# A graph-attention and expert block on one core: how many expert chunks stand ahead of the first edge exponentials, and how many between the exchanges of the second sort

## The chip, the cores and the metric

The kernel runs on one core of a Trainium2 chip. The time is that of the whole program on the device, in microseconds, as the median of several runs. A profile is one more execution of the same program; its span, from the first to the last instruction, is a little shorter than the time of that execution.

The engines are TensorE (PE: matrix products; PEld is its loading of the stationary operand), VectorE (DVE), ScalarE (ACT: function tables), GpSimd (POOL: here it does nothing but gathers and scatters with an index per row) and SyncE (SP: it starts DMAs and waits). Each runs its own instructions in its own program's order; semaphores join them.

## What is computed

```python
x = x + conv(layernorm(x))              # a 3x3 convolution with weights made per position
t = tokens(x)                           # 4 x 4096 tokens of 128
u = layernorm(t)
h = u @ W_gat                           # 4 heads x 4 experts
e = leaky_relu(a_src[src] + a_dst[dst]) # 524288 edges and a loop for each token
alpha = exp(e - max over dst) / sum over dst
agg = segment_sum(h[src] * alpha, dst) + b_gat
scores = mean over heads of layernorm(agg)
best two of 4 experts, weights by softmax
out = sum over experts e of g_e * (gelu(u @ W1[e] + b1[e]) @ W2[e] + b2[e])
t = t + out
```

There are 16384 tokens, and the edges' indices are drawn up to 32768: an edge with a destination out of range counts nowhere, and one with a source out of range reads the last token. The edges come in no order. The kernel sorts them by their destination, so that a sum over a destination's edges becomes a scan along a row.

## The kernel before

**Three parts.** First the convolution, in 32 chunks of 512 tokens. Then the edges and the experts, side by side. At the end the routing weights and the sum of the experts' outputs, chunk by chunk.

**The edges.** They are split in two lists of 262144. VectorE sorts a list as a bitonic network over 128 partitions of 2048 keys. Steps between keys of one partition are comparisons on VectorE (L1601, L1602, L1608). For steps between partitions the list is transposed: this is an *exchange*, 14 of them per list, numbered 0 to 13 for the first list and 14 to 27 for the second. TensorE transposes the list block by block into four banks of PSUM (L955), and ScalarE copies them back (`take_exchange`, L1125, L1130, L1133, semaphore `act_placed`). An even exchange is followed by a short merge on VectorE, an odd one by a long merge over the eleven bits within a partition, in which VectorE needs neither of the two; the next exchange starts when the first quarter of that merge is sorted.

The edges with both ends in range, nearly all in the first list, go through the attention scans, 16384 to a step; the second list gives the few that are left over, and counts. The scans run in 8 steps k of two halves u, on all engines in the order of `halves_of_steps`: two steps written out, a loop, five steps written out. Half (k, u) has:

- on GpSimd: 64 gathers of the source rows, `rows_of(u)` (L747, into `sb_rows_g`); after them for u = 0 the fetch of one row per partition that has to be corrected, `fetch_fix(k-1)`, and for u = 1 its store, `store_fix(k-1)` (L751);
- on VectorE: for u = 0 `chain_runs(k-1)`, which makes the index for that fetch (`fix_i`, L1888) early on and later waits for ScalarE's exponentials (L1902); for u = 1 `mend(k-1)`, which corrects the fetched row with exponentials by ScalarE (L1923) and thereby releases `store_fix`; then `edge_scans(k, u)`: scores from the gathered rows (L1833), their running maximum, the differences (L1860), then, with ScalarE's exponentials, products (L1862) and a scan (L1870), and last the source indices of the next step, `new_sources`, for which GpSimd's next gathers wait;
- on ScalarE: `chain_exponentials` (L1163) or `fix_exponentials` (L1167), and `edge_exponentials` (L1171 to L1177).

**The second list's sort** is put between these halves by `SORTED_BY`: exchanges 14 to 17 stand ahead of the scans of half (0, 1), 18 to 21 ahead of half (1, 0), 22 and 23 ahead of (1, 1), and 24 to 27 behind it, ahead of the loop. ScalarE and VectorE both follow that order; TensorE knows exchanges and experts only.

**The experts** take the 32 chunks of 512 tokens through all four experts. A chunk is 8 products into four banks of PSUM on TensorE (L966), a gelu for each on ScalarE (L1148), 4 x 8 products more (L976) and four copies of the result (L1156), then two stores (L1159). The banks of the first products are those of the exchanges, so chunks and exchanges take turns on TensorE: `for n in range(28): exchange(n); over_experts(pe, experts, n)`, and ScalarE the same. How many chunks stand behind which exchange is in one table, `EXPERT_CHUNKS` (L80): the key is the exchange, -1 stands for ahead of exchange 0. Ahead of the chunks behind exchange 13 both engines wait for the search over the first list (`search_over`). On ScalarE the chunks behind 13 stand directly ahead of the exponentials of half (0, 0):

```python
            def exchanges(first, end):
                for n in range(first, end):
                    take_exchange(n)
                    if n == EXCHANGES - 1:
                        act.wait_ge(search_over, 1)
                    over_experts(act, expert_copies, n)

            over_experts(act, expert_copies, -1)
            exchanges(0, EXCHANGES)
```

The halves come after this, and each calls `exchanges` ahead of its exponentials for the exchanges that `SORTED_BY` gives it.

`over_experts` writes an odd first or last chunk out and puts pairs into a loop, also a single pair.

Of the kernel before, what the change touches and what calls it, by code (L numbers as in the profile page):

```python
# [76 lines left out]
ROUNDS = -(-EDGES // WIN) + 1  # L77
KEYS_FROM = CHUNKS // 2 + 6
EXCHANGES = 2 * (LOG_E - LOG_C)
EXPERT_CHUNKS = {-1: 13, 13: 11, 15: 1, 17: 1, 19: 1, 21: 1, 23: 1, 25: 1, 27: 2}  # L80
SKIP = float(1 << 20)
TR, FA = True, False

# [6 lines left out]
def metaformer_block(nc, x, Wr, br, gamma, beta, mean, var, Ws, bs, Wi, bi,  # L90
# [3 lines left out]
    with ctx:  # L94
# [350 lines left out]
        def expert_chunks(n):  # L445

            first = sum(v for k, v in EXPERT_CHUNKS.items() if k < n)
            return first, first + EXPERT_CHUNKS.get(n, 0)

        assert sum(EXPERT_CHUNKS.values()) == PAIRS * CHUNKS  # L450

# [415 lines left out]
        def _(pe):  # L867
# [115 lines left out]
            for n in range(EXCHANGES * LISTS):  # L983
                exchange(n)
                if n == EXCHANGES - 1:
# [5 lines left out]
                    pe.wait_ge(search_over, 1)  # L991
                elif n in EXPERT_CHUNKS:
                    pe.wait_ge(act_placed, 4 * (n + 1))
# [1118 lines left out]
```

## Time and profile before

| | |
|---|---|
| median of 3 runs | 3064.05 us (3051.78 to 3066.08) |
| the profiled execution | 3066.25 us, span 3064.3 us |
| busy: TensorE products | 1025.3 us, 33% of the span |
| busy: VectorE | 1923.7 us, 63% |
| busy: ScalarE | 778.7 us, 25% |
| busy: GpSimd | 1373.9 us, 45% |

A busy share is a mean over stages that are bound by different engines. The convolution lasts until some 540 us, the first list's sort and search until 1194 us, with the first 13 expert chunks; the second list's sort stands between 1194 and 1766 us beside the first steps of the scans; the other steps run to about 2830 us, and the routing and the sum of the experts' outputs end the span. So the place of the change is read from the stretch between 1194 and 1800 us: which engine's wait ends last there, and what released it. In the rows below "idle" in brackets is the time that the engine stood still ahead of an instruction, and behind the arrow is what ended it; the issue of a DMA by ScalarE (ACTq) is not counted as busy and lies within its idle times.

### The profile page before, as it was taken

How to read it: one execution, taken by the hardware profiler on the slowest of the kernel's cores; microseconds unless marked ns; L12 is line 12 of the kernel's file. 1: busy time of each engine (PE TensorE's matmuls, PEld its weight loads, DVE VectorE, ACT ScalarE, POOL GpSimd, SP SyncE).
4: the chain of work that ended last, by engine and by line, in shares of the span. 5: the costliest groups of instructions: out<-in, count | busy, mean ns of one | idle time of the engine just before them, and what ended most of it. 6: DMA issues, size and time to landing. Idle time of an engine off the chain costs nothing.

```text
span 3064.3 us, 21930 instructions
## 1 busy us (share of the span) xinstructions
PE 1025.3 (33%) x4867; PEld 689.8 (23%) x4867; DVE 1923.7 (63%) x3770; ACT 778.7 (25%) x1570; POOL 1373.9 (45%) x1352
## 2 busy tenths in 40 slices
PE   6777775799311003996442610000000000000000
PEld 4445454466211002664331410000000000000000
DVE  5999899999999839957885932113502211201788
ACT  3555553344111001444332310000000000000344
POOL 0000000000000067777747667777776777763750
PEclk8776775899655556997666765555555555555555
DMA  2222327922000111222211131121311311102567
GB/s 57 65 72 69 79 68 278 312 72 82 18 0 0 9 24 33 76 88 53 53 32 36 27 68 23 19 20 31 28 23 17 43 18 19 21 7 84 169 209 228
DMA packets 246705, 201.88 MB, mean 66 GB/s; under 512 B 88922, under 2 KB 194904, under 8 KB 246105
## 3 DMA queue, kind: packets, MB, share of 16 engines
q1 hardware_dynamic: 173192, 113.95, 13.5%
q0 software_dynamic: 50112, 44.45, 8.1%
q10 hardware_dynamic: 23314, 42.60, 4.1%
q14 instruction: 65, 0.52, 0.1%
q8 instruction: 22, 0.36, 0.0%
HBM read 93.82 MB, written 107.07 MB: 66 GB/s over the span
## 4 chain that ended last, share of the span: by engine, by line
POOL 28%; DVE 22%; PE 19%; DVEq 12%; issue 12%; ACT 3%; DMA 3%; SPq 0%; ACTq 0%; POOLq 0%
POOL sb_rows_g L747 26%; PE bank L976 6%; DVE sb_xi L1601 6%; PE bank L966 6%; DVEq L1617 4%; DVE sb_xi L1608 2%; PE bank L892 2%; DVE sb_inv L1332 2%; DVE sb_hid_y L1461 2%; DVEq L1363 2%; DVEq L1353 1%; PE bank L955 1%; DVE sb_y_new L2069 1%; DVE sb_stats L1305 1%; PE bank L973 1%
## 5 line engine op out<-in xcount | busy, mean ns | idle before, releaser
L747 POOL DMA_INDIRECT sb_rows_g<-scr_node,sb_srcs x1024 | 1048.9, 1024 | 312.1 <-issue 312.1
L1608 DVE TENSOR_TENSOR sb_xi<-sb_xi 128x512 f32<-128x512 f32 (+2 forms) x852 | 427.0, 566 | 23.6 <-ACT sb_xi L1125 9.3
L1833 DVE TENSOR_TENSOR sb_score<-sb_rows_g,sb_df 128x256 f32<-128x256 f32 x16 | 10.9, 681 | 559.2 <-DMA sb_rows_g<-scr_node,sb_srcs 558.6
L747 POOL DMA_INDIRECT sb_hid_y<-scr_level,sb_row_at x8 | 8.2, 1028 | 577.8 <-DVE sb_row_at L1391 575.7
L966 PE MATMUL bank<-sb_tnT_in,sb_w 128*128 128x512 f32 x512 | 246.8, 636 | 56.5 <-DVE sb_sinks L1706 33.0
L976 PE MATMUL bank<-sb_w,sb_hid_y 128*128 128x128 f32 x2048 | 262.6, 281 | 0.0
L1601 DVE TENSOR_TENSOR sb_xi<-sb_xi 128x1024 f32<-128x1024 f32 (+2 forms) x258 | 243.3, 943 | 25.3 <-ACT sb_xi L1130 9.3
L976 PEld LDWEIGHTS bank<-sb_w,sb_hid_y 128*128 128x128 f32 x2048 | 238.2, 191 | 29.0 <-issue 29.0
L1602 DVE TENSOR_TENSOR sb_xi<-sb_xi 128x1024 f32<-128x1024 f32 (+2 forms) x258 | 243.8, 945 | 0.0
L955 PE MATMUL bank<-sb_ident,sb_xi 128*128 128x128 f32 x448 | 99.9, 411 | 395.0 <-DVE sb_xi L1602 211.5
L1148 ACT ACTIVATE sb_hid_y<-bank,sb_b1c 128x512 f32<-128x512 f32 x256 | 163.8, 691 | 245.3 <-issue 159.9
L742 POOL DMA_DIRECT2D scr_adst_at_starts<-sb_zeros x1 | 1.1, 1059 | 492.9 <-DMA sb_xi<-in_L_ffn_edge_index 492.9
L1171 ACT ACTIVATE sb_keep<-sb_drop 128x1280 f32<-128x1280 f32 x16 | 20.3, 1269 | 683.5 <-DVE sb_drop L1860 683.5
L1326 DVE TENSOR_TENSOR sb_prod<-sb_xi,sb_wv 128x1152 f32<-128x1152 f32 x128 | 172.7, 1349 | 23.2 <-ACT sb_xi L1031 18.5
L955 PEld LDWEIGHTS bank<-sb_ident,sb_xi 128*128 128x128 f32 x448 | 85.5, 216 | 407.7 <-DVE sb_xi L1602 215.9
L1332 DVE TENSOR_REDUCE sb_inv<-sb_prod 128x128 f32<-128x1152 f32 x128 | 172.0, 1344 | 5.4 <-issue 0.5
L747 POOL DMA_INDIRECT sb_agg<-scr_state,sb_posi x128 | 132.1, 1032 | 44.8 <-issue 38.7
L751 POOL DMA_INDIRECT scr_adst_at_starts<-sb_node,sb_posi x128 | 132.8, 1037 | 42.2 <-issue 42.2
L892 PE MATMUL bank<-sb_wi,sb_xnT 128*128 128x128 f32 x768 | 143.7, 333 | 0.0
L966 PEld LDWEIGHTS bank<-sb_tnT_in,sb_w 128*128 128x128 f32 x512 | 100.8, 205 | 181.7 <-issue 113.8
L1156 ACT ACTIVATE sb_y_new<-bank 128x512 f32<-128x512 f32 x128 | 76.4, 597 | 243.5 <-PE bank L976 243.5
L997 PE MATMUL bank<-sb_ident,sb_sinks 128*128 128x128 f32 x1 | 0.5, 476 | 388.4 <-DVE sb_sinks L1952 388.4
(318 smaller groups left out, 1908.6 us busy)
## 6 DMA issues: line engine op xcount, KB each, us to landing
scr_expert_out<-sb_y_new ACTq DMA_DIRECT2D x64, 512.0 KB, 3.8
sb_y_in<-scr_expert_out SPq DMA_DIRECT2D x32, 1024.0 KB, 6.7
scr_state<-sb_zeros POOLq DMA_DIRECT2D x6, 4096.0 KB, 53.9
sb_rows_g<-scr_node,sb_srcs POOLq DMA_INDIRECT x1024, 2.4
scr_state<-sb_state SPq DMA_DIRECT2D x16, 768.0 KB, 3.3
scr_tnT<-sb_tnT SPq DMA_DIRECT2D x34, 256.0 KB, 2.0
sb_tnT_in<-scr_tnT ACTq DMA_DIRECT2D x34, 256.0 KB, 2.6
sb_xa<-in_x SPq DMA_DIRECT2D x64, 128.0 KB, 2.5
```

The costliest lines, as they stand in the source:

```text
L747: pool.indirect_dma_start(to, None, table, bass.IndirectOffsetOnAxis(ap=index, axis=0), **kw).then_inc(s, 16)
L751: pool.indirect_dma_start(table, bass.IndirectOffsetOnAxis(ap=index, axis=0), of, None, bounds_check=bound, oob_is_err=False).then_inc(s, 16)
L892: last = pe.matmul(po[:, j * C:(j + 1) * C], xnT[:, u, r, 2 * j:2 * j + P], wi[:, :], start=FA, stop=j == 2)
L955: last = pe.transpose(bank[b][:, m * P:(m + 1) * P], src[:, (4 * b + m) * P:(4 * b + m + 1) * P], ident[:, :])
L966: pe.matmul(bank[n % 4][:, :], w1[:, e, a * P:(a + 1) * P], tnT_in[:, u], start=TR, stop=TR).then_inc(hid_psum, 1)
L976: last = pe.matmul(po[:, e * C:(e + 1) * C], hid[u][:, 2 * e + a, r * P:(r + 1) * P], w2[:, e, a], start=FA, stop=e == EXPERTS - 1 and a == 1)
L1148: act.activation(hid[v][:, n], bank[n % 4][:, :], ACT.Gelu, bias=b1c[:, n // 2, n % 2:n % 2 + 1]).then_inc(hid_ready, 1)
L1326: return dve.tensor_tensor(to.rearrange("p (g f k) -> p g f k", g=GROUPS, k=KK), patch.rearrange("p (g f k) -> p g f k", g=GROUPS, k=KK), ...
L1332: dve.tensor_reduce(inv[:, r], prod[:, r % 2 * TAPS:(r % 2 + 1) * TAPS].rearrange("p (o k) -> p o k", k=KK), AX.X, ALU.add)
L1601: dve.tensor_tensor(vb[:, :, 0], va[:, :, 0], va[:, :, 1], ALU.min)
L1602: last = dve.tensor_tensor(vb[:, :, 1], va[:, :, 0], va[:, :, 1], ALU.max)
L1608: last = dve.tensor_tensor(vb[:, :, d, :, c], va[:, :, d, :, 0], va[:, :, d, :, 1], ALU.min if c == d else ALU.max)
```

## The change

One line, the table of chunks. Behind exchange 13 there are 4 chunks where there were 11. The seven others stand behind exchanges of the second list: 2 for 1 behind 15, 17, 19, 21 and 25, and 3 for 1 behind 23. The 13 ahead of the first exchange and the 2 behind the last stay.

```diff
-EXPERT_CHUNKS = {-1: 13, 13: 11, 15: 1, 17: 1, 19: 1, 21: 1, 23: 1, 25: 1, 27: 2}
+EXPERT_CHUNKS = {-1: 13, 13: 4, 15: 2, 17: 2, 19: 2, 21: 2, 23: 3, 25: 2, 27: 2}
```

On ScalarE behind exchange 15, before (L1130 are the copies of exchange 15, L1148 to L1159 a chunk with its load of the next tokens and its two stores, L1125 the copies of exchange 16):

```order
L1130 ACTIVATE sb_xi<-bank,sb_signs 128x512 x4
L1148 ACT_TABLE_LOAD
L1148 ACTIVATE sb_hid_y<-bank,sb_b1c 128x512 x8
L1151 DMA sb_tnT_in<-scr_tnT 128x512
L1156 ACTIVATE sb_y_new<-bank 128x512 x4
L1159 DMA scr_expert_out<-sb_y_new 64x4x512 x2
L1125 ACTIVATE sb_xi<-bank 128x128x2 x8
```

The same place after the change:

```order
L1130 ACTIVATE sb_xi<-bank,sb_signs 128x512 x4
L1148 ACT_TABLE_LOAD
L1148 ACTIVATE sb_hid_y<-bank,sb_b1c 128x512 x8
L1151 DMA sb_tnT_in<-scr_tnT 128x512
L1156 ACTIVATE sb_y_new<-bank 128x512 x4
L1159 DMA scr_expert_out<-sb_y_new 64x4x512 x2
L1148 ACTIVATE sb_hid_y<-bank,sb_b1c 128x512 x8
L1151 DMA sb_tnT_in<-scr_tnT 128x512
L1156 ACTIVATE sb_y_new<-bank 128x512 x4
L1159 DMA scr_expert_out<-sb_y_new 64x4x512 x2
L1125 ACTIVATE sb_xi<-bank 128x128x2 x8
```

A second chunk with its copies, load and stores stands between the copies of exchange 15 and those of exchange 16; behind 17, 19, 21 and 25 it is the same.

On ScalarE between exchange 23 and the exponentials of `mend(0)` (L1167) and of half (1, 1) (L1171), before:

```order
L1130 ACTIVATE sb_xi<-bank,sb_signs 128x512 x4
L1148 ACT_TABLE_LOAD
L1148 ACTIVATE sb_hid_y<-bank,sb_b1c 128x512 x8
L1151 DMA sb_tnT_in<-scr_tnT 128x512
L1156 ACTIVATE sb_y_new<-bank 128x512 x4
L1159 DMA scr_expert_out<-sb_y_new 64x4x512 x2
L1167 ACT_TABLE_LOAD
L1167 ACTIVATE sb_fixe<-sb_fixe 128x8
L1171 ACTIVATE sb_keep<-sb_drop 128x1280
```

The same place after the change, from the stores of the first of the three chunks on (L462 is the loop of one turn around the other two):

```order
L1159 DMA scr_expert_out<-sb_y_new 64x4x512 x2
L462 UNCONDITIONAL_BRANCH
L1148 ACTIVATE sb_hid_y<-bank,sb_b1c 128x512 x8
L1151 DMA sb_tnT_in<-scr_tnT 128x512
L1156 ACTIVATE sb_y_new<-bank 128x512 x4
L1159 DMA scr_expert_out<-sb_y_new 64x4x512 x2
L1148 ACTIVATE sb_hid_y<-bank,sb_b1c 128x512 x8
L1151 DMA sb_tnT_in<-scr_tnT 128x512
L1156 ACTIVATE sb_y_new<-bank 128x512 x4
L1159 DMA scr_expert_out<-sb_y_new 64x4x512 x2
L462 REGISTER_ALU
L462 COMPARE_AND_BRANCH
```

The two rows of L1167 follow directly behind the branch, so three chunks stand ahead of the exponentials of `mend(0)` where there was one.

## Rows read from the trace of the kernel before

**Rows 1.** The page: shares of the last chain by engine; the costliest group.

```profile
POOL 28%; DVE 22%; PE 19%; DVEq 12%; issue 12%; ACT 3%; DMA 3%; SPq 0%; ACTq 0%; POOLq 0%
...
L747 POOL DMA_INDIRECT sb_rows_g<-scr_node,sb_srcs x1024 | 1048.9, 1024 | 312.1 <-issue 312.1
```

**Rows 2.** Waits of GpSimd from 1769 us on: us in total, times, longest.

```profile
POOL sb_rows_g L747 <- issue: 214.6, 704, 0.3
POOL sb_fixs L747 <- DVE sb_fix_i L1888: 44.2, 3, 20.3
```

**Rows 3.** Timeline of GpSimd: start, us, instruction, idle before and its releaser.

```profile
1566.89 1.18 POOL L747 DMA_INDIRECT sb_fixs<-scr_state,sb_fix_i  x1 [39.97 <-DVE sb_fix_i L1888]
...
1656.72 1.01 POOL L751 DMA_INDIRECT scr_state<-sb_fixo,sb_fix_i  x1 [0.30 <-issue]
...
1769.13 1.01 POOL L747 DMA_INDIRECT sb_fixs<-scr_state,sb_fix_i  x1 [20.30 <-DVE sb_fix_i L1888]
```

**Rows 4.** Timeline of VectorE: exponentials of half (0, 0), and of half (1, 0).

```profile
1356.84 0.42 DVE L1860 TENSOR_TENSOR sb_drop<-sb_drop,sb_reset 128x256 f32<-128x256 f32 x1
1389.96 2.28 DVE L1862 TENSOR_TENSOR sb_new<-sb_rows_g,sb_new 128x1024 f32<-128x1024 f32 x1 [32.70 <-ACT sb_new L1174]
...
1578.05 2.29 DVE L1862 TENSOR_TENSOR sb_new<-sb_rows_g,sb_new 128x1024 f32<-128x1024 f32 x1 [1.64 <-ACT sb_new L1174]
```

**Rows 5.** Timeline of ScalarE behind the loop of the eleven chunks.

```profile
1387.06 1.28 ACT L1171 ACT_TABLE_LOAD   x1 [1.84 <-issue]
```

**Rows 6.** Timeline of TensorE: where three chunks of the eleven begin.

```profile
1247.60 7.03 PE L966 MATMUL bank<-sb_tnT_in,sb_w 128*128 128x512 f32 x16
...
1264.60 7.06 PE L966 MATMUL bank<-sb_tnT_in,sb_w 128*128 128x512 f32 x16
...
1281.61 7.32 PE L966 MATMUL bank<-sb_tnT_in,sb_w 128*128 128x512 f32 x16
```

**Rows 7.** Timeline of ScalarE behind the chunks after exchanges 15 to 25.

```profile
1426.49 1.32 ACTq L1159 DMA_DIRECT2D scr_expert_out<-sb_y_new  x2
1432.18 0.69 ACT L1125 ACTIVATE sb_xi<-bank 128x256 f32<-128x256 f32 x2 [5.72 <-PE bank L955]
...
1474.90 1.27 ACT L1171 ACTIVATE sb_keep<-sb_drop 128x1280 f32<-128x1280 f32 x1 [12.10 <-DVE sb_drop L1860]
...
1523.96 0.66 ACT L1125 ACTIVATE sb_xi<-bank 128x256 f32<-128x256 f32 x2 [5.67 <-PE bank L955]
...
1560.75 1.28 ACT L1163 ACT_TABLE_LOAD   x1 [1.34 <-issue]
1567.86 0.41 ACT L1163 ACTIVATE sb_chain_e<-sb_chain_e 4x256 f32<-4x256 f32 x1 [5.82 <-DVE sb_chain_e L1900]
...
1631.07 0.21 ACT L1167 ACTIVATE sb_fixe<-sb_fixe 128x8 f32<-128x8 f32 x1 [4.13 <-DVE sb_fixe L1920]
...
1718.68 0.66 ACT L1125 ACTIVATE sb_xi<-bank 128x256 f32<-128x256 f32 x2 [5.68 <-PE bank L955]
```

**Rows 8.** Timeline of VectorE: `mend(0)`, gathered rows of (1, 1), index of `chain_runs(1)`.

```profile
1631.31 0.18 DVE L1923 TENSOR_TENSOR sb_cprev<-sb_cprev,sb_fixe 128x20 f32<-128x20 f32 x1 [0.28 <-ACT sb_fixe L1167]
...
1657.80 0.68 DVE L1833 TENSOR_TENSOR sb_score<-sb_rows_g,sb_df 128x256 f32<-128x256 f32 x1 [24.10 <-DMA sb_rows_g<-scr_node,sb_srcs]
...
1768.12 0.16 DVE L1888 TENSOR_TENSOR sb_fix_i<-sb_fix_f 128x1 int32<-128x1 f32 x1
```

**Rows 9.** Stretches: length, busy PE, PEld, DVE, ACT, POOL, granted clock, DMA.

```profile
1425.90:1431.00 5.10, 0.00 (x0) 0.00 (x0) 4.95 (x7) 0.56 (x1) 3.88 (x5) 0.70 0.61 213
1431.00:1434.70 3.70, 3.67 (x16) 3.27 (x16) 3.53 (x14) 2.06 (x6) 2.79 (x4) 0.50 0.12 12
1437.90:1441.60 3.70, 3.63 (x16) 2.82 (x16) 3.32 (x14) 2.07 (x4) 2.90 (x3) 0.54 0.06 6
1442.30:1459.50 17.20, 16.39 (x84) 10.76 (x84) 16.60 (x15) 7.29 (x11) 13.24 (x14) 1.00 0.13 24
1498.00:1502.00 4.00, 3.99 (x5) 1.85 (x6) 3.80 (x5) 2.12 (x3) 3.08 (x4) 0.50 0.50 91
```

## The prediction

> **What bounds the kernel now.** I began with the page: the chain that ended last has GpSimd in front, with 28% of the span, and the costliest group is GpSimd's gathers of source rows, 1024 of them at 1.02 us [rows 1]. Then the waits of GpSimd from 1769 us to the end: the commonest is "issue", 0.3 us between one gather and the next, 704 times; for VectorE's `fix_i` it waits 44.2 us, of which 20.3 us is the very first wait of that stretch [rows 2]. So from 1769 us on one gather follows another, and an end that moves is a start that moves. The timeline of GpSimd shows what started it: at 1769.13 it comes out of a wait of 20.30 us for `fix_i` of L1888, and before that at 1566.89 out of one of 39.97 us for the same [rows 3]. Both are the corrections of a step's edges (`fetch_fix`), which VectorE releases in `chain_runs`, behind the sorting of the second list. The end therefore hangs on one number: **when VectorE reaches `chain_runs(1)`**, 1768.12 us in this execution [rows 8]. What GpSimd does ahead of each wait has that wait as its slack.
>
> What VectorE waits for on the way there is ScalarE. It needs exponentials for each half step, and the copies of each transposition, and ScalarE does both in its program's order, between the copies of the expert chunks. The largest such wait stands at the first exponentials: the scores are done at 1357.26, and the product with the exponentials begins at 1389.96, after 32.70 us [rows 4]. Those are the last two of the eleven chunks. That is what the change takes away.
>
> **The gain.** With 4 chunks instead of 11, ScalarE is through at about 1265 us, since the fifth chunk of the list began on TensorE at 1264.60 [rows 6], long ahead of 1357. The wait that then stays is that of a half step which finds ScalarE free, 1.64 us [rows 4]. VectorE is 32.70 - 1.64 = 31.1 us earlier. I count shifts from here: **-31.1 us**.
>
> **The price of one more chunk.** In a row of chunks one begins 17.00 us after the other (1247.60, 1264.60, 1281.61), at full clock [rows 6]. Behind an exchange a chunk has cover: VectorE is merging, and ScalarE and TensorE are idle until it is done. How much is left of that cover is ScalarE's idle time ahead of the next thing that VectorE wants of it. One more chunk costs 17.0 us less that idle time. Three of them hold the issue of a chunk's two stores, 1.32 us, which the profile does not count as busy, and this comes off. Exchange by exchange [rows 7]:
>
> - after 15, one more: idle 5.72 - 1.32 = 4.4 us; costs 12.6. VectorE starts exchange 16 later. Shift -18.5.
> - after 17, one more: idle 12.10 us ahead of the second half step's exponentials; costs 4.9. That is with a first chunk at full clock, as here; at half clock at first it costs more. The row that decides: after the one chunk behind exchange 15 TensorE had nothing for 5.1 us, and the transpositions then ran at a granted clock of 0.50 (the 1.2 GHz level); a second series 3.2 us behind them brought the clock back, and the chunk behind 17 ran at 1.00 throughout, while the one behind 19 began with 4 us at 0.50 [rows 9]. Afterwards, the transpositions of exchange 16 follow the second chunk at once (their keys have long been sorted), so TensorE is done at 1425.9 - 31.1 + 17.0 + 2 = 1414, and then idles some 5.6 us until those of exchange 17 at 1437.9 - 18.5 = 1419.4. There is no second series shortly ahead of them, so I take the half clock. Against the full one, 4 us at half the speed lose 2 us; I take 2.2. Cost 7.1, lower bound 4.9. Shift -11.4.
> - after 19, one more: idle 5.67 with the same 1.3 in it, so 4.4; costs 12.6. Shift +1.2. Here VectorE reaches `chain_runs(0)`, so GpSimd comes out of its first wait at 1568 instead of 1566.89: **nothing of the 31 us has arrived at GpSimd**.
> - after 21, one more: idle 5.82 us ahead of the chain's exponentials; costs 11.2. Shift +12.4.
> - after 23, two more, in a loop: 34.0 and 0.5 us for leaving the loop (1.84 us of issue ahead of a table load behind a loop [rows 5] against 1.34 behind a straight chunk [rows 7]), less 4.13 idle ahead of the exponentials of `mend(0)`; costs 30.4. Shift +42.8 at the product of L1923, which stood at 1631.31 [rows 8].
> - Now a cover that is real: right behind `mend(0)` VectorE waits 24.10 us for gathered rows, until 1657.80 [rows 8]. The rows come with GpSimd's first wait, 1.2 us later. VectorE now arrives at 1633.7 + 42.8 = 1676.5 and finds them. Shift 1676.5 - 1657.8 = **+18.7**.
> - after 25, one more, as a loop of one turn: idle 5.68 with the same 1.3 of issue in it, so 4.4; costs 17.0 + 0.5 - 4.4 = 13.1. Shift **+31.8**.
> - after 27 two chunks stand before and after. `chain_runs(1)` goes from 1768.1 to 1800.
>
> Three queues are passed. GpSimd: `store_fix(0)`, at 1656.72 without a wait [rows 3], waits for `mend(0)` until about 1675; the 64 gathers behind it are then some 18 us late, which its next wait of 20.30 us covers. ScalarE's own DMAs (one load, two stores per chunk) move with the chunks, and the next use of the stores is in the last stage. SyncE stores keys of the second list behind VectorE's last merge and shifts with it. No term can fall below nothing, since each is a chunk's 17.0 us less an idle time that is shorter.
>
> **The sum.** -31.1 + 12.6 + 7.1 + 12.6 + 11.2 + 30.4 - 24.1 (shorter or longer by what the rows move) + 13.1 = +31.8 us. With the full clock at exchange 17 it is 29.6. If the loops of one turn cost 1 us more each, or a chunk 17.3 for 17.0, it is up to 36. The profiled execution took 3066.25 us, 1.95 more than its span of 3064.3, and is 2.2 above the median of 3064.05; a shift adds to either. Forecast 3064.05 + 31.8 = **3096 us**.
>
> The Trainium skill bears on the term of exchange 17: "TensorE: Matmul & The Clock Gate", section "HAM oscillation — how this bites in real kernels", says that a pause in which TensorE waits lets the throttle return, so that the next work starts slowly. By that page the chunks behind 17 begin at the half clock and the sum is 31.8; by the row of that chunk as it is, at 1.00, it is 29.6. The row of the pause behind exchange 15 speaks for the page here.
>
> **Rivals.** *The mend is not late* (8%). The largest term is that of exchange 23. If ScalarE got to `mend`'s exponentials ahead of the gathered rows, 30.4 and the 24.1 would both drop out, and what stays is +1.2 + 13.1, about +14: 3078 us. It would need ScalarE to be free by 1659; with one chunk it was free at 1631.07 - 4.13 = 1626.9 [rows 7], so with three, begun 12.4 late, it is at 1673.8. For it speaks only that the path through `mend` was never late in this trace; against it, that ScalarE has the exponentials behind all three chunks in its program.
>
> *The added chunks are covered* (4%), the other side. If the second chunk ran wholly beside VectorE's merges, the 31.1 us would stay: the first wait of GpSimd would end so much sooner (39.97 us of it leave room), the gathered rows and with them both ends of the second wait too: 3033 us. The place is the idle time of ScalarE behind each exchange; the point from which it decides is a chunk of at most 4.4 us more behind 15, 19 and 25, or, to break even over all seven, one of 17.0 - 31.8 / 7 = 12.5 us. A chunk at full clock takes 17.0 and TensorE is busy nearly throughout, so the trace speaks against it.
>
> *More of the start at half clock* (5%). If pairs behind 21, 23 and 25 met a slower TensorE than the single chunk did, or the loops cost more than the 0.5 us: 2.2 us each and 1.5 us per loop, up to +41, 3105 us. These chunks already begin at 0.50 in this trace, as behind 19 [rows 9], so little is left to lose.
>
> That the change does not do what it says can be left out: the program's order shows the chunks in their new places on TensorE and ScalarE.
>
> **How the numbers follow.** Forecast 83%, rivals 8, 4 and 5%. What this measurement can tell from no change is 0.5%, some 15 us; the first rival lies just inside it. Faster 0.04, within 0.5% 0.10 (the first rival and a little of the forecast's lower edge), slower 0.86. The range: sum from 29.6 to 36, the three runs of before lie between 3051.78 and 3066.08, and a base lower by 10 us or the first rival's edge take it down to 3080; the third rival takes it up to 3106.
>
> **What would show it.** VectorE's wait ahead of the first product falls from 32.7 to under 2 us, and the product begins near 1359. GpSimd's first wait for `fix_i` stays at some 41 us and ends near 1568. The wait for gathered rows ahead of L1833 near 1658 is gone, and in its place VectorE waits some 30 us for ScalarE in `mend`, and GpSimd some 17 us in `store_fix`. ScalarE's idle times behind exchanges 15, 19, 21 and 25 shrink to nothing. GpSimd's second wait ends near 1801, and from there every row stands 32 us later. The prediction is wrong if VectorE's merge behind a pair is not kept waiting, if a chunk in a pair costs less than 17 us, or if GpSimd is found waiting again behind 1801 where it did not.

## The result, and the profile after

The changed kernel takes 3089.1 us (median of 10 runs, 3078.64 to 3098.66), the kernel before 3061.43 us (10 runs, 3051.78 to 3069.11): slower, at a ratio of **1.0089** (95% interval 1.0073 to 1.0106), or 27.7 us by the medians. Forecast were 3096 us and a shift of +31.8.

The page of the changed kernel, its span and the two rows that answer to [rows 1]:

```profile
span 3078.9 us, 21692 instructions
...
POOL 31%; PE 19%; DVE 18%; issue 13%; DVEq 10%; DMA 4%; ACT 4%; ACTq 1%; SPq 0%; POOLq 0%
...
L747 POOL DMA_INDIRECT sb_rows_g<-scr_node,sb_srcs x1024 | 1049.3, 1025 | 312.2 <-issue 312.2
```

The gathers cost what they did; there are as many. The two spans differ by only 14.6 us, because this execution had run its first part faster: the first chunk behind exchange 13, ahead of which nothing is changed, began on TensorE at 1179.10 us, against 1194.36 before.

Timeline of TensorE, before:

```profile
1194.36 6.10 PE L966 MATMUL bank<-sb_tnT_in,sb_w 128*128 128x512 f32 x8 [33.05 <-DVE sb_sinks L1706]
```

and after:

```profile
1179.10 6.25 PE L966 MATMUL bank<-sb_tnT_in,sb_w 128*128 128x512 f32 x9 [33.05 <-DVE sb_sinks L1706]
```

So two traces are laid over each other at that instruction. A **shift** from here on is the time of a row since that chunk, less the same in the trace of before: to this trace 15.26 us are added before it is compared. From the chunk to the end of the span there were 3064.3 - 1194.36 = 1869.9 us, and there are 3078.9 - 1179.10 = 1899.8: +29.9 us, which fits the medians.

Timeline of VectorE after the change, at the waits that the prediction went through:

```profile
1344.95 2.29 DVE L1862 TENSOR_TENSOR sb_new<-sb_rows_g,sb_new 128x1024 f32<-128x1024 f32 x1 [2.98 <-ACT sb_new L1174]
...
1401.43 7.21 DVE L1608 TENSOR_TENSOR sb_xi<-sb_xi 128x128 f32<-128x128 f32 x32 [13.56 <-ACT sb_xi L1125]
...
1452.15 2.28 DVE L1862 TENSOR_TENSOR sb_new<-sb_rows_g,sb_new 128x1024 f32<-128x1024 f32 x1 [9.10 <-ACT sb_new L1174]
...
1512.07 12.35 DVE L1608 TENSOR_TENSOR sb_xi<-sb_xi 128x128 f32<-128x128 f32 x40 [11.62 <-ACT sb_xi L1125]
...
1553.10 0.16 DVE L1888 TENSOR_TENSOR sb_fix_i<-sb_fix_f 128x1 int32<-128x1 f32 x1
1566.80 0.81 DVE L1902 TENSOR_TENSOR sb_chain_n<-sb_tails,sb_chain_e 4x640 f32<-4x640 f32 x1 [11.75 <-ACT sb_chain_e L1163]
...
1659.31 0.18 DVE L1923 TENSOR_TENSOR sb_cprev<-sb_cprev,sb_fixe 128x20 f32<-128x20 f32 x1 [29.58 <-ACT sb_fixe L1167]
...
1661.71 0.68 DVE L1833 TENSOR_TENSOR sb_score<-sb_rows_g,sb_df 128x256 f32<-128x256 f32 x1
...
1733.67 0.42 DVE L1601 TENSOR_TENSOR sb_xi<-sb_xi 128x256 f32<-128x256 f32 x1 [10.64 <-ACT sb_xi L1125]
...
1782.06 0.16 DVE L1888 TENSOR_TENSOR sb_fix_i<-sb_fix_f 128x1 int32<-128x1 f32 x1
```

The one wait of 32.70 us [rows 4] is down to 2.98. In its place stand six: 13.56 behind exchange 15, 9.10 behind 17, 11.62 behind 19, 11.75 behind 21, 29.58 in `mend(0)` and 10.64 behind 25, all on ScalarE. The wait for gathered rows at L1833, 24.10 us [rows 8], is gone: VectorE comes too late for it.

Timeline of GpSimd after the change, against [rows 3]:

```profile
1554.12 1.19 POOL L747 DMA_INDIRECT sb_fixs<-scr_state,sb_fix_i  x1 [39.01 <-DVE sb_fix_i L1888]
...
1661.01 1.45 POOL L751 DMA_INDIRECT scr_state<-sb_fixo,sb_fix_i  x1 [18.42 <-issue]
...
1783.08 1.01 POOL L747 DMA_INDIRECT sb_fixs<-scr_state,sb_fix_i  x1 [31.34 <-DVE sb_fix_i L1888]
```

The first wait is as long as before and ends 2.5 us later (1554.12 + 15.26 against 1566.89). The second ends 29.2 us later (1783.08 + 15.26 against 1769.13), and that is the loss: 29.2 of the 29.9 us to the end. In between `store_fix(0)` stands still for 18.42 us. The page puts that down to "issue"; by the time, it is `mend(0)`, whose product began at 1659.31, just ahead.

Behind that second wait nothing is caught up. Waits of GpSimd from 1783 us on, against [rows 2]:

```profile
POOL sb_rows_g L747 <- issue: 214.6, 704, 0.3
POOL sb_fixs L747 <- DVE sb_fix_i L1888: 55.2, 3, 31.3
```

Without its first wait it waits 23.9 us for the index in either trace.

### The profile page after: what moved, and what is told of

Same layout as the page of the kernel before. It is cut to its first block, busy times and chain, and to the rows that moved or that the text cites. A ratio compares the mean times of both kernels' runs of the same rounds, so it can differ in the third digit from the quotient of the medians.

```text
span 3078.9 us, 21692 instructions
## 1 busy us (share of the span) xinstructions
PE 995.5 (32%) x4867; PEld 669.2 (22%) x4867; DVE 1923.8 (62%) x3770; ACT 778.2 (25%) x1570; POOL 1375.1 (45%) x1352
## 4 chain that ended last, share of the span: by engine, by line
POOL 31%; PE 19%; DVE 18%; issue 13%; DVEq 10%; DMA 4%; ACT 4%; ACTq 1%; SPq 0%; POOLq 0%
POOL sb_rows_g L747 25%; PE bank L976 7%; PE bank L966 6%; POOL scr_adst_at_starts L751 4%; DVE sb_xi L1601 4%; DVEq L1617 3%; DVE sb_xi L1608 2%; DVE sb_inv L1332 2%; DVEq L1363 2%; DVEq L1353 2%; PE bank L955 2%; PE bank L892 1%; DVE sb_stats L1305 1%; PE bank L973 1%; DVE sb_y_new L2069 1%
## 5 line engine op out<-in xcount | busy, mean ns | idle before, releaser
L1608 DVE TENSOR_TENSOR sb_xi<-sb_xi 128x512 f32<-128x512 f32 (+2 forms) x852 | 427.0, 566 | 48.5 <-ACT sb_xi L1125 34.4
L1833 DVE TENSOR_TENSOR sb_score<-sb_rows_g,sb_df 128x256 f32<-128x256 f32 x16 | 10.9, 683 | 537.2 <-DMA sb_rows_g<-scr_node,sb_srcs 536.6
L955 PE MATMUL bank<-sb_ident,sb_xi 128*128 128x128 f32 x448 | 91.0, 383 | 436.0 <-DVE sb_xi L1602 254.6
L1148 ACT ACTIVATE sb_hid_y<-bank,sb_b1c 128x512 f32<-128x512 f32 x256 | 164.6, 691 | 240.8 <-PE bank L966 238.9
L1171 ACT ACTIVATE sb_keep<-sb_drop 128x1280 f32<-128x1280 f32 x16 | 20.3, 1269 | 649.1 <-DVE sb_drop L1860 649.1
L955 PEld LDWEIGHTS bank<-sb_ident,sb_xi 128*128 128x128 f32 x448 | 78.4, 201 | 446.7 <-DVE sb_xi L1602 257.9
L892 PE MATMUL bank<-sb_wi,sb_xnT 128*128 128x128 f32 x768 | 134.0, 316 | 0.0
```

What stands on the lines that cost most here:

```text
L892: last = pe.matmul(po[:, j * C:(j + 1) * C], xnT[:, u, r, 2 * j:2 * j + P], wi[:, :], start=FA, stop=j == 2)
L955: last = pe.transpose(bank[b][:, m * P:(m + 1) * P], src[:, (4 * b + m) * P:(4 * b + m + 1) * P], ident[:, :])
L1148: act.activation(hid[v][:, n], bank[n % 4][:, :], ACT.Gelu, bias=b1c[:, n // 2, n % 2:n % 2 + 1]).then_inc(hid_ready, 1)
L1608: last = dve.tensor_tensor(vb[:, :, d, :, c], va[:, :, d, :, 0], va[:, :, d, :, 1], ALU.min if c == d else ALU.max)
```

## The experiments

All seven are the kernel before with another table of chunks, so all compute the same. Each asks where a chunk costs something, and how much. Their profiles are laid over that of before at the first chunk behind 13, as above.

**One part undone: the mend free again.** The changed table, but without the extra pair behind 23, which stands behind 27, the last exchange, instead.

```diff
-EXPERT_CHUNKS = {-1: 13, 13: 4, 15: 2, 17: 2, 19: 2, 21: 2, 23: 3, 25: 2, 27: 2}
+EXPERT_CHUNKS = {-1: 13, 13: 4, 15: 2, 17: 2, 19: 2, 21: 2, 23: 1, 25: 2, 27: 4}
```

> The changed table, but with 1 chunk behind exchange 23 as before the change, and the two others behind exchange 27 (4 there). Theory (each chunk costs 17 us less ScalarE's idle time ahead of what VectorE wants next, and the chunks of 23 are the largest term): the shift is +13.8 us when VectorE comes to mend(0), as in the changed kernel, but the exponentials of mend(0) are no longer behind two more chunks, so VectorE still waits for its gathered rows at L1833 and the shift falls to +2.5 us, that of GpSimd's first wait; the pair behind 25 adds 10 to 13. The four chunks behind 27 stand behind the index for GpSimd's second wait and delay only scans that wait 51 us for rows. Against before +12 to +16 us (ratio 1.004 to 1.005), 14 to 17 us faster than the changed kernel. GpSimd's wait of 18 us in store_fix(0) is gone. Rival (position does not matter: seven chunks taken from behind 13 cost what they cost, wherever they go): as the changed kernel, +28 us, ratio 1.009, or slower, since four chunks at the end delay the next scans by 34 us.

Measured: 3070.0 us against 3059.39, ratio 1.0042 (1.0021 to 1.0064). VectorE in `mend(0)` and at the gathered rows:

```profile
1626.47 0.18 DVE L1923 TENSOR_TENSOR sb_cprev<-sb_cprev,sb_fixe 128x20 f32<-128x20 f32 x1 [0.28 <-ACT sb_fixe L1167]
...
1642.91 0.69 DVE L1833 TENSOR_TENSOR sb_score<-sb_rows_g,sb_df 128x256 f32<-128x256 f32 x1 [13.91 <-DMA sb_rows_g<-scr_node,sb_srcs]
```

Seven chunks have left their place behind 13, as in the change, and over half of the loss is gone. The wait of 29.58 us in `mend(0)` is 0.28, and the rows are waited for again, which lets 13.91 us of lateness fall away. So it is not the number of chunks moved that costs: most of the loss came from the pair behind 23. What stays, +10.0 us at GpSimd's second wait (584.81 us after the first chunk, which began at 1181.36, against 574.77), is under the 12 to 16 expected: the chunks behind 15, 17 and 19 lost less to TensorE's half clock here than in the changed kernel (see below), and GpSimd's first wait ended 0.9 us sooner than before instead of 2.5 later.

**One part alone: only the pair behind 23.**

```diff
-EXPERT_CHUNKS = {-1: 13, 13: 11, 15: 1, 17: 1, 19: 1, 21: 1, 23: 1, 25: 1, 27: 2}
+EXPERT_CHUNKS = {-1: 13, 13: 9, 15: 1, 17: 1, 19: 1, 21: 1, 23: 3, 25: 1, 27: 2}
```

> Before, with only the two chunks for exchange 23 taken from behind 13: 9 behind 13, 3 behind 23, all else as before. Theory: with 9 chunks ScalarE is free some 34 us sooner, at about 1352 us of the trace of before, ahead of the scores at 1357, so the gain at the first exponentials is the same 29.7 us as with 4 chunks. It reaches GpSimd's first wait (39.97 us of room). Behind 23 the two chunks cost 34 - 4.1 = 30 us at mend(0), and VectorE's 24.1 us wait for rows, now 29.7 earlier itself, covers none of it: VectorE comes to L1833 at 1633.9 for 1657.8, shift -24. GpSimd's second wait ends 24 us earlier. Against before -24 us (ratio 0.992). Rival (position does not matter): two chunks of the seven, 2/7 of +28, so +8 us (1.003). Rival (GpSimd cannot start sooner than it did, whatever VectorE gains): 0.

Measured: 3036.87 us against 3059.39, ratio 0.9931 (0.9906 to 0.9955): **faster**. VectorE at the first exponentials:

```profile
1354.68 2.29 DVE L1862 TENSOR_TENSOR sb_new<-sb_rows_g,sb_new 128x1024 f32<-128x1024 f32 x1 [2.98 <-ACT sb_new L1174]
```

GpSimd:

```profile
1532.22 1.19 POOL L747 DMA_INDIRECT sb_fixs<-scr_state,sb_fix_i  x1 [9.56 <-DVE sb_fix_i L1888]
...
1738.19 1.01 POOL L747 DMA_INDIRECT sb_fixs<-scr_state,sb_fix_i  x1 [20.29 <-DVE sb_fix_i L1888]
```

The first wait is 9.56 us where it was 39.97, so GpSimd can start earlier once VectorE lets it; the second ends 25.5 us sooner (its chunk began at 1188.94, so 549.25 us after it against 574.77). Two chunks fewer behind 13 bring the whole gain at the first exponentials: the wait is 2.98 us, as with four chunks there, and the product comes 29.9 us sooner. The other five that the change took away from there brought nothing more.

**The same pair where nothing waits for it.**

```diff
-EXPERT_CHUNKS = {-1: 13, 13: 11, 15: 1, 17: 1, 19: 1, 21: 1, 23: 1, 25: 1, 27: 2}
+EXPERT_CHUNKS = {-1: 13, 13: 9, 15: 1, 17: 1, 19: 1, 21: 1, 23: 1, 25: 1, 27: 4}
```

> Before, with two chunks taken from behind 13 and put behind exchange 27, the last of the second list: 9 behind 13, 4 behind 27. Theory: the gain at the first exponentials, 29.7 us, meets no added chunk until GpSimd's second wait has ended, so both of GpSimd's waits end 29.7 us sooner and the end with them: -30 us (ratio 0.990), about 3032 us. Behind 27 ScalarE comes 34 us later to the exponentials of chain_runs(1), and VectorE's 51.4 us wait for the gathered rows of half (2, 1) shrinks by that to about 17 us. Rival (position does not matter): +8 us (1.003). Rival (GpSimd cannot start sooner): 0. A mixed rival (the chunks behind 27 do cost, as those behind 23 do): -30 + 34 - 12, so about -8 us (0.997).

Measured: 3032.05 us against 3059.39, ratio **0.9903** (0.9871 to 0.9934), the lowest median of all these versions and ahead of both kernels; its interval overlaps those of the runs with one or two more chunks behind 23. GpSimd's two waits, of which the second ends 30.5 us sooner (544.28 us after the first chunk, which began at 1191.02):

```profile
1533.98 1.19 POOL L747 DMA_INDIRECT sb_fixs<-scr_state,sb_fix_i  x1 [10.74 <-DVE sb_fix_i L1888]
...
1735.30 1.00 POOL L747 DMA_INDIRECT sb_fixs<-scr_state,sb_fix_i  x1 [21.48 <-DVE sb_fix_i L1888]
```

and VectorE behind them:

```profile
1783.99 0.81 DVE L1902 TENSOR_TENSOR sb_chain_n<-sb_tails,sb_chain_e 4x640 f32<-4x640 f32 x1 [47.64 <-ACT sb_chain_e L1163]
...
1821.26 0.69 DVE L1833 TENSOR_TENSOR sb_score<-sb_rows_g,sb_df 128x256 f32<-128x256 f32 x1 [16.28 <-DMA sb_rows_g<-scr_node,sb_srcs]
```

Here VectorE has its longest wait of this part on ScalarE, 47.64 us, and it costs nothing: the gathers of half (2, 1) land later still, and it waits 16.28 us more for them. Before the change this wait for rows, which is the cover, was 51.44 us:

```profile
1854.75 0.68 DVE L1833 TENSOR_TENSOR sb_score<-sb_rows_g,sb_df 128x256 f32<-128x256 f32 x1 [51.44 <-DMA sb_rows_g<-scr_node,sb_srcs]
```

**Beyond that cover.** Four chunks behind the last exchange instead of two more.

```diff
-EXPERT_CHUNKS = {-1: 13, 13: 11, 15: 1, 17: 1, 19: 1, 21: 1, 23: 1, 25: 1, 27: 2}
+EXPERT_CHUNKS = {-1: 13, 13: 7, 15: 1, 17: 1, 19: 1, 21: 1, 23: 1, 25: 1, 27: 6}
```

> Before, with four chunks taken from behind 13 and put behind exchange 27: 7 behind 13, 6 behind 27. Theory: the gain at the first exponentials is no larger than with 9 chunks (ScalarE is free ahead of the scores either way), -29.7 us at both waits of GpSimd. Behind 27 ScalarE now comes 68 us later to the exponentials, of which VectorE's wait for rows covers 51: mend(1) ends at 1801.5 + 68 - 29.7 = 1840 of the trace of before, and GpSimd comes to store_fix(1) at about 1852 - 29.7 = 1822, so it waits 17 us there. Against before -30 + 17, so -12 to -16 us (ratio about 0.995). VectorE's wait for the rows of half (2, 1) is gone. Rival (whatever stands behind 27 is free): -30 us (0.990), as with four there.

Measured: 3046.15 us against 3059.39, ratio 0.9954 (0.9934 to 0.9974). VectorE waits for ScalarE, and no longer for the rows:

```profile
1817.16 0.81 DVE L1902 TENSOR_TENSOR sb_chain_n<-sb_tails,sb_chain_e 4x640 f32<-4x640 f32 x1 [80.77 <-ACT sb_chain_e L1163]
...
1838.23 0.69 DVE L1833 TENSOR_TENSOR sb_score<-sb_rows_g,sb_df 128x256 f32<-128x256 f32 x1
```

and GpSimd for VectorE:

```profile
1837.19 1.02 POOL L751 DMA_INDIRECT scr_state<-sb_fixo,sb_fix_i  x1 [20.95 <-DVE sb_fixo L1925]
```

This is the form that the loss of the change has behind 23, one step further on: once the cover is used up, `mend` is late and GpSimd stands still, here for 20.95 us where 17 were expected. What stands behind 27 is free only as far as VectorE's wait for rows reaches.

**One chunk behind 15 alone.**

```diff
-EXPERT_CHUNKS = {-1: 13, 13: 11, 15: 1, 17: 1, 19: 1, 21: 1, 23: 1, 25: 1, 27: 2}
+EXPERT_CHUNKS = {-1: 13, 13: 10, 15: 2, 17: 1, 19: 1, 21: 1, 23: 1, 25: 1, 27: 2}
```

> Before, with one chunk for exchange 15 taken from behind 13: 10 behind 13, 2 behind 15. Theory: the last chunk behind 13 ends 17.0 us sooner, still later than the scores, so the first product is 17 us sooner; the second chunk behind 15 costs 12.6 to 13.4 us (17 less ScalarE's idle time of 4.4), and what stays, -4 us, reaches both waits of GpSimd and the end: ratio 0.9985 to 0.999. Rival (only the chunks behind 23 and the half clock matter, a second chunk behind a merge is covered by it): -17 us (0.9945).

Measured: 3057.75 us against 3059.64, ratio 0.9993 (0.9976 to 1.001), so no difference that the interval shows, and well above the 0.9945 of a covered chunk. In the trace the first product comes 17.4 us sooner (178.21 us after the first chunk, against 195.60), and the index for GpSimd's first wait 4.3 us (367.18 against 371.51): the second chunk behind 15 costs 13.1 us of the 17.4. At the second wait the shift is -7.0 us: the gathers between the two took 2.3 us less than in the trace of before.

**One chunk behind 25 alone.**

```diff
-EXPERT_CHUNKS = {-1: 13, 13: 11, 15: 1, 17: 1, 19: 1, 21: 1, 23: 1, 25: 1, 27: 2}
+EXPERT_CHUNKS = {-1: 13, 13: 10, 15: 1, 17: 1, 19: 1, 21: 1, 23: 1, 25: 2, 27: 2}
```

> Before, with one chunk for exchange 25 taken from behind 13: 10 behind 13, 2 behind 25. Theory: -17 us at the first product and at GpSimd's first wait (room 39.97 us); the second chunk behind 25 costs 10 us if the first of the pair runs at full clock from its start, as in the changed kernel, or 12.6 us if it begins at half clock, as before. End -4 to -7 us (ratio 0.9975 to 0.9985). Rival (covered by the merge): -17 us (0.9945).

Measured: 3055.25 us against 3059.64, ratio 0.999 (0.9978 to 1.0002): a little above what was expected, and with 1 inside the interval; the trace says more. At the gathered rows the shift is -20.0 us (443.40 against 463.44), at the second index -7.5 (566.28 against 573.76): 12.6 us for the second chunk. Why that is more than the 10.0 us in the changed kernel is seen in the clock below.

**One chunk behind 23 alone.**

```diff
-EXPERT_CHUNKS = {-1: 13, 13: 11, 15: 1, 17: 1, 19: 1, 21: 1, 23: 1, 25: 1, 27: 2}
+EXPERT_CHUNKS = {-1: 13, 13: 10, 15: 1, 17: 1, 19: 1, 21: 1, 23: 2, 25: 1, 27: 2}
```

> Before, with one chunk for exchange 23 taken from behind 13: 10 behind 13, 2 behind 23. Theory: -17 us at the first product and at GpSimd's first wait. The second chunk behind 23 costs 17 - 4.1 = 12.9 us at mend(0), but VectorE then still waits for its gathered rows (1657.8 - 17 = 1640.8, VectorE there at 1633.7 - 4.1 = 1629.6, a wait of some 11 us instead of 24.1), so nothing of it reaches GpSimd's second wait: -17 us at the end (ratio 0.9945). One chunk more is free here where two cost. Rival (cost in proportion, half of what two chunks cost behind 23): with two the end was 24 us sooner out of a gain of 29.7, so -17 + 3 = -14 us; rival (as behind 15): -4 us.

Measured: 3039.16 us against 3059.64, ratio 0.993 (0.9911 to 0.995). VectorE:

```profile
1616.83 0.18 DVE L1923 TENSOR_TENSOR sb_cprev<-sb_cprev,sb_fixe 128x20 f32<-128x20 f32 x1 [10.54 <-ACT sb_fixe L1167]
...
1630.47 0.68 DVE L1833 TENSOR_TENSOR sb_score<-sb_rows_g,sb_df 128x256 f32<-128x256 f32 x1 [11.07 <-DMA sb_rows_g<-scr_node,sb_srcs]
```

VectorE waits 10.54 us in `mend(0)`, and then 11.07 us for the rows, where it was 24.10: what it loses at the one it does not wait for at the other. The second chunk behind 23 is free, where the one behind 15 costs 13 us. The shift at the second wait is -20.5 us, 3.5 more than the 17 expected; 2.5 of that is that the gathers ahead of L1833 took 88.4 us from GpSimd's first wait on, against 90.9 before.

## Why the prediction was right, and where its terms missed

| step | shift forecast | measured | cost forecast | measured |
|---|---|---|---|---|
| first product (L1862) | -31.1 | -29.8 | | |
| start of exchange 16's merge (L1608), behind 15 | -18.5 | -16.4 | 12.6 | 13.4 |
| product of half (0, 1), behind 17 | -11.4 | -9.2 | 7.1 | 7.2 |
| `chain_runs(0)` and GpSimd's first wait, behind 19 | +1.2 | +2.5 | 12.6 | 11.7 |
| `chain_runs(0)`'s exponentials (L1902), behind 21 | +12.4 | +13.8 | 11.2 | 11.3 |
| `mend(0)` (L1923), behind 23 | +42.8 | +43.3 | 30.4 | 29.5 |
| gathered rows (L1833) | +18.7 | +19.2 | -24.1 | -24.1 |
| `chain_runs(1)` and GpSimd's second wait, behind 25 | +31.8 | +29.2 | 13.1 | 10.0 |

Each measured shift is a row above plus 15.26, less its row of before; two of those rows are not in the groups, both of VectorE:

```profile
1433.08 7.21 DVE L1608 TENSOR_TENSOR sb_xi<-sb_xi 128x128 f32<-128x128 f32 x32
...
1568.30 0.81 DVE L1902 TENSOR_TENSOR sb_chain_n<-sb_tails,sb_chain_e 4x640 f32<-4x640 f32 x1 [0.48 <-ACT sb_chain_e L1163]
```

The path was the one forecast: the gain is spent by the time of GpSimd's first wait, the pair behind 23 is the largest term, 24.1 us of it are caught by the wait for rows, and what is left passes to the end.

Two terms were off by more than 1 us. **The gain at the first exponentials** was put at 32.70 - 1.64, with the wait of a half step in which ScalarE has its table loaded. It leaves 2.98 us, because the load of the table stands on the path: it was held until the scores were done and only then ran. ScalarE after the change:

```profile
1342.05 1.28 ACT L1171 ACT_TABLE_LOAD   x1 [92.28 <-DVE sb_drop L1860]
1343.35 1.27 ACT L1171 ACTIVATE sb_keep<-sb_drop 128x1280 f32<-128x1280 f32 x1
```

It had 92 us in which to load it. What holds the load there stays open. It is not the form of the chunks ahead of it: with four chunks `over_experts` writes the last one out, with nine or seven a loop ends there, and the load was held in both forms (for 6.20 us with four chunks behind 27, for 40.62 us with six), with the same 2.98 us for VectorE.

**The term of exchange 25** was 13.1 and measured 10.0. Of that 0.4 is the loop, whose end cost 0.1 us here (1.49 against 1.35 ahead of L1125); most of the rest is TensorE's clock. The trace of before had the chunk behind 25 begin at half clock, and the prediction took the same. In the changed kernel it did not, while the pair behind 17 began so, as the prediction chose there (stretches of the changed kernel, columns as in [rows 9]):

```profile
1406.20:1410.00 3.80, 3.68 (x16) 3.15 (x16) 3.37 (x15) 2.08 (x4) 3.19 (x3) 0.50 0.03 3
1410.70:1414.70 4.00, 3.97 (x5) 1.85 (x6) 3.78 (x5) 0.84 (x2) 3.09 (x4) 0.50 0.05 5
...
1692.30:1695.80 3.50, 3.45 (x16) 3.08 (x16) 3.07 (x14) 1.99 (x3) 2.74 (x2) 0.56 0.08 8
1696.70:1700.70 4.00, 3.96 (x10) 1.84 (x11) 3.85 (x5) 3.42 (x5) 3.09 (x4) 1.00 0.05 5
```

With one chunk more behind 25 alone, the same pair began at 0.50:

```profile
1667.10:1671.10 4.00, 4.00 (x5) 1.82 (x6) 3.85 (x5) 1.96 (x3) 3.09 (x4) 0.50 0.06 6
```

Five matrix products in four microseconds there, ten here. From the first product of that chunk to the first of the next it took 19.26 us there and 16.98 here, and that pair cost 12.6 us, this one 10.0. So the term takes either value by the clock at its start, and the forecast held the dearer one.

The clock goes with the smaller misses too. From the first product of the first chunk behind an exchange to the start of the chunk's second half (L973), the trace of before has 10.06, 7.92, 10.38, 10.22, 10.18 and 10.23 us behind 15 to 25, the changed kernel 10.98, 10.27, 9.58, 10.41, 9.85 and 7.88. The differences are +0.9, +2.4, -0.8, +0.2, -0.3 and -2.4; the costs missed by +0.8, +0.1 (2.2 were taken for the clock there), -0.9, +0.1, -0.9 (0.4 of it the loop) and -3.1.

At which level a chunk begins does not follow from the table. The changed kernel and the run with the mend free again have the same table up to exchange 21. Ahead of the pair behind 19 TensorE had been idle for 20.17 and 20.18 us and had then run the same 16 transpositions in 3.68 us. The first four microseconds of the pair in the changed kernel:

```profile
1473.50:1477.50 4.00, 3.94 (x6) 1.73 (x7) 3.76 (x5) 2.22 (x4) 3.09 (x4) 0.57 0.32 75
```

and with the mend free again:

```profile
1474.10:1478.10 4.00, 3.98 (x10) 1.83 (x11) 3.79 (x5) 3.57 (x5) 3.09 (x4) 1.00 0.41 82
```

So a term behind an exchange could have come out up to 2.3 us off by the clock alone, and that the sum is within 2.6 us of the shift in the trace is in part luck: -3.1 behind 25 and -0.9 behind 19 and 23 stand against +1.3 at the first product and +0.8 behind 15.

The choice of the half clock behind 17 came true, but its reason does not hold up. It was that a second series of transpositions, 3.2 us behind the first, had brought the clock back in the trace of before. Six of the tables have a single chunk behind 15 and with it that second series, 3.2 to 3.6 us behind. The chunk behind 17 then began at 1.00 in three of them (before, four chunks behind 27, two behind 23) and at 0.50 to 0.56 in the other three (three behind 23, six behind 27, two behind 25). With two chunks behind 15 it began at 0.50 to 0.53 in all three tables.

The rivals: that `mend` is not late would have given 3078 us; it is late by 29.58 us, and the changed table with its single chunk behind 23 shows what that alone is worth (1.0042 against 1.0089). That the added chunks are covered is refuted one by one: behind 15 and behind 25 the gain of 17 us shrinks to 4.3 and 7.5 in the traces. It is true of one place that the rival did not name: one chunk behind 23 is covered, not by a merge but by the wait for rows. More of the start at half clock did not come: the pairs behind 21 and 23 began at 0.50, as the single chunks had, and the one behind 25 at 1.00.

The transpositions behind the pause of 5.86 us ahead of exchange 17, and the first four microseconds of the chunk behind them, ran at 0.50. The Trainium skill, "TensorE: Matmul & The Clock Gate", section "HAM oscillation — how this bites in real kernels", has a pause of TensorE bring the slow clock back; the trace agrees there. The same page of the Trainium skill, section "Part 1: The HAM clock gate (the "warmup" mystery)", says that one kernel meets different numbers of slow products from run to run. The pair behind 19, at 0.57 in one execution and at 1.00 in another behind the same work, agrees with that.

## What to carry to other kernels

When work is moved out of a long wait, ask of each new place what the engine's idle time ahead of the next wanted result is, and add up the shifts in the program's order: a block that takes 17.0 us cost 13 behind one exchange and nothing behind another, and two of them behind that other one put `mend` some 30 us later, of which the changed kernel's wait for rows then caught 24. Take away only as much as the wait needs: two chunks of the eleven gave all of the gain, and the other five were moved for nothing but cost. The best place found for a block is behind the instruction that releases the bounding engine and ahead of a wait that is longer than the block, and it is good only up to the length of that wait.

## What the runs showed of the hardware

- The load of ScalarE's table ahead of the first edge exponentials was not done in the 92 us of idle time before it, but after the wait for the scores, at 1.28 us on the path. Behind the chunk of exchange 21 in the trace of before it ran ahead of the wait [rows 7, 1560.75 us]. What decides it was not tried.
- The granted clock at the start of a chunk was 0.57 in one execution and 1.00 in another behind the same work and the same idle time (20.17 and 20.18 us). A start at 0.50 instead of 1.00 cost 2.3 us for a chunk (19.26 against 16.98 us; 5 products in the first 4 us instead of 10).
- The first part, which the change does not touch, took 15.26 us more in one profiled execution than in the other. Spans of two traces could not be compared; rows counted from a common instruction could, to some 2.5 us: 64 gathers alone took from 88.4 to 90.9 us, and a chunk differed by 2.3 with the clock. What made the first part faster was not tried.
